# A decoder layer on one core: the cross attention's prologue in another order, and the reads of the shifted scores issued by SyncE

## What was changed

SyncE's list now issues both the writes and the reads: after the write of each odd head from the third on, it issues the reads of two earlier heads; ScalarE issues none of them any more. In the cross attention's prologue the keys come before the second batch's output projection, the queries of a batch right behind the turning of its rows, one key band is made in each batch's part, and the values (now in PSUM bank 0) between the second and the third batch's queries. GpSimd copies the first two query tiles once the first four queries are there, and it is TensorE, ahead of the first scores, that waits for the values.

```diff
--- before.py
+++ after.py
@@ -250,9 +250,26 @@
                 load_x(2)
                 for dst, src in ((wv[:], t["wv"]), (bvb[:], t["bv"].to_broadcast([P, P]))):
                     sp.dma_start(dst, src).then_inc(v_in, 16)
+                def read(h):
+                    sp.wait_ge(w_land[h % 4], 32 * (h // 4 + 1))
+                    if h == 2:
+                        sp.wait_ge(pp, HG)
+                    if h == 3:
+                        sp.wait_ge(pl, HG)
+                    if h == 4:
+                        sp.wait_ge(xe, B)
+                    if h >= RING:
+                        sp.wait_ge(s_neg, QB * (h - RING + 1))
+                    sp.dma_start(bd[:, h % RING, :, :].rearrange("p r j -> p (r j)"),
+                                 shifted(h)).then_inc(r_land[h % RING], 16)
+
                 sp.wait_ge(padz, 1)
-                for h in range(HEADS):
-                    write(h)
+                for h in range(HEADS + 2):
+                    if h < HEADS:
+                        write(h)
+                    if h >= 3 and h % 2:
+                        read(h - 3)
+                        read(h - 2)
                     if h == 7:
                         for dst, src in ((c["wf"][:], t["wf"]), (c["bf"][:], t["bf"].to_broadcast([P, D])),
                                          (c["bo"][:], t["bo"].to_broadcast([P, D])), (c["negc"][:], t["negc"]),
@@ -352,13 +369,6 @@
                     act.activation(probT[:, blk % 2, n % 4, :, :], psT[n % 2].rearrange("p (j i) -> p j i", j=QB),
                                    ACT.Exp, scale=-1.0).then_inc(s_exp, 1)
 
-                def read(h):
-                    act.wait_ge(w_land[h % 4], 32 * (h // 4 + 1))
-                    if h >= RING:
-                        act.wait_ge(s_neg, QB * (h - RING + 1))
-                    act.dma_start(bd[:, h % RING, :, :].rearrange("p r j -> p (r j)"),
-                                  shifted(h)).then_inc(r_land[h % RING], 16)
-
                 def first_high(m):
                     made, kind, it, bank = FIRST_STACKS[m]
                     high(m, made, kind, it % HG, bank)
@@ -403,26 +413,17 @@
                 first_high(3)
                 first_high(4)
                 pos_high(1)
-                read(0)
-                read(1)
                 pos_high(2)
                 row_pair(8)
                 pos_high(3)
                 row_pair(10)
                 for q in range(1, B):
                     rows_T(q)
-                read(2)
-                act.wait_ge(pl, HG)
-                read(3)
                 row_pair(12)
                 for s in range(N + LAG):
                     it, k = s // UNITS, s % UNITS
                     if k % 2 == 0 and EARLY + s // 2 < N // 2:
                         row_pair(EARLY + s // 2)
-                    if s > 2 and k % 8 in (0, 6):
-                        h = 2 * ((s + 10) // 8) + (k % 8 == 0)
-                        if h < HEADS:
-                            read(h)
                     if it + 2 < ITS and k in (1, 3):
                         kind = FOR_BD if k == 1 else FOR_Q
                         high(stack_no(it, kind), projection_no(it, FOR_Q), kind, (it + 2) % HG)
@@ -805,11 +806,14 @@
                                        c["bo"][:].rearrange("p (a d) -> p a d", a=1).to_broadcast([P, T, D]),
                                        ALU.add).then_inc(s["x1bo"], 1)
 
+                pool.wait_ge(s["q_stack"], HG)
+                bring_q(0, 0)
+                bring_q(0, 1)
                 pool.wait_ge(s["v2"], B)
-                pool.wait_ge(s["q_stack"], HG)
+                bring_v(0, 0)
                 pool.wait_ge(s["x1"], NT)
-                bring_q(0, 0)
-                for k in range(1, T):
+                residual(0)
+                for k in range(2, T):
                     bring_q(0, k)
                     bring_v(0, k - 1)
                     residual(k - 1)
@@ -855,6 +859,10 @@
                                    k2s[:].rearrange("p g b m -> p (g b) m").bitcast(F32), ACT.Identity,
                                    scale=c["negc"][:, 2 + r:3 + r]).then_inc(s["k_band"], 1)
 
+                def queries_high(*which):
+                    for n in which:
+                        query_high(n)
+
                 act.activation(rstd[:, 0:1], epsc[:], ACT.Sqrt).then_inc(s["warm"], 1)
                 act.wait_ge(s["warm"], 1)
                 att_T(0)
@@ -866,27 +874,26 @@
                 act.wait_ge(s["k_ps"], 1)
                 act.activation(k2h[:].rearrange("p g b m -> p g (b m)"), psum[:, 4:8, 0:B * M2], ACT.Identity,
                                scale=c["negc"][:, 1:2]).then_inc(s["k_high"], 1)
+                x1_T(0)
                 att_T(2)
+                key_band(0)
+                queries_high(0, 1)
+                root(1)
+                queries_high(2, 3)
                 att_T(3)
-                root(1)
-                x1_T(0)
-                for n in range(HG):
-                    query_high(n)
+                key_band(1)
+                x1_T(1)
+                queries_high(4, 5)
                 root(2)
-                x1_T(1)
-                key_band(0)
-                key_band(1)
-                query_high(HG)
-                query_high(HG + 1)
+                queries_high(6, 7)
+                key_band(2)
+                x1_T(2)
+                queries_high(8, 9)
                 root(3)
-                key_band(2)
-                query_high(HG + 2)
-                query_high(HG + 3)
+                queries_high(10, 11)
                 key_band(3)
-                for b in range(2, B):
-                    x1_T(b)
-                    for n in range(HG * b, HG * b + HG):
-                        query_high(n)
+                x1_T(3)
+                queries_high(12, 13, 14, 15)
 
                 def exp(b, u):
                     act.wait_ge(s["sub"], CU * b + u + 1)
@@ -985,28 +992,32 @@
                     v.scalar_tensor_tensor(q2s[:, n // HG, n % HG, :], psum[:, 4 + n % HG, :], SCALE2,
                                            q2h[:, n % 2, :].bitcast(F32), ALU.mult, ALU.add).then_inc(s["q_stack"], 1)
 
+                def query_stacks(*which):
+                    for n in which:
+                        query_stack(n)
+
                 sums(0)
-                sums(1)
                 hat(0)
                 v.wait_ge(s["k_high"], 1)
                 v.scalar_tensor_tensor(k2s[:].rearrange("p g b m -> p g (b m)"), psum[:, 4:8, 0:B * M2], 1.0,
                                        k2h[:].rearrange("p g b m -> p g (b m)").bitcast(F32), ALU.mult,
                                        ALU.add).then_inc(s["k_stack"], 1)
+                sums(1)
+                query_stacks(0, 1)
+                hat(1)
+                query_stacks(2, 3)
                 sums(2)
-                hat(1)
-                for n in range(HG):
-                    query_stack(n)
+                query_stacks(4, 5)
+                hat(2)
+                query_stacks(6, 7)
                 sums(3)
-                hat(2)
-                for n in range(HG, 2 * HG):
-                    query_stack(n)
-                hat(3)
-                for n in range(2 * HG, B * HG):
-                    query_stack(n)
                 v.wait_ge(s["v_ps"], 1)
                 for b in range(B):
-                    v.tensor_copy(v2o[:, b, :, 0:HD], psum[0:M2, bankO, b * D:(b + 1) * D]
+                    v.tensor_copy(v2o[:, b, :, 0:HD], psum[0:M2, 0, b * D:(b + 1) * D]
                                   .rearrange("m (h d) -> m h d", h=H)).then_inc(s["v2"], 1)
+                query_stacks(8, 9)
+                hat(3)
+                query_stacks(10, 11, 12, 13, 14, 15)
 
                 def shift(b, u):
 
@@ -1088,38 +1099,47 @@
                     pe.wait_ge(s["attT"], b + 1)
                     times(b, wide[:, b, :], c["wf"][:], s["y_ps"])
 
+                def queries(b):
+                    pe.wait_ge(s["x1T"], b + 1)
+                    for n in range(HG * b, HG * b + HG):
+                        if n >= HG:
+                            pe.wait_ge(s["q_stack"], n - HG + 1)
+                        pe.matmul(psum[:, 4 + n % HG, :], c["wq2"][:, n % HG, :], x1T[:, b, :], start=True,
+                                  stop=True).then_inc(s["q_ps"], 1)
+
+                def turn_x1(b):
+                    pe.wait_ge(s["x1"], T * (b + 1))
+                    turn(b, x1, b, s["x1T_ps"])
+
                 turn(0, attn, 0, s["attT_ps"])
                 turn(1, attn, 1, s["attT_ps"])
                 for b in range(B):
                     last = pe.transpose(psum[:, 4, b * M2:(b + 1) * M2], c["ctx"][:, b, :], ident[0:M2, 0:M2])
                 last.then_inc(s["cT_ps"], 1)
                 self_out(0)
-                self_out(1)
                 pe.wait_ge(s["cT"], 1)
                 for g in range(HG):
```

(27 more changed lines are left out.)

## The computation

```python
def _L0_attn_ref(x, ...):                  # self attention
    xn = (x - mu) * rsqrt(var + EPS) * gamma + beta
    q, k, val = (xn @ W + b for W, b in ...)           # (b, s, 16, 8)
    p = (pe @ Wpos).reshape(s, H, HD)
    AC = einsum('bihd,bjhd->bhij', q + u, k)
    BD = _relative_shift(einsum('bihd,jhd->bhij', q + v, p))
    attn = softmax((AC + BD) / sqrt(d), axis=-1)
    return einsum('bhij,bjhd->bihd', attn, val).reshape(b, s, d) @ Wf + bf

def _L0_xattn_ref(x1, x2, wq, wk, wv, wo, bo):   # cross attention, x2: (4, 77, 128)
    q, k, v = x1 @ wq.T, x2 @ wk.T, x2 @ wv.T          # split into 16 heads
    attn = softmax(einsum('bhnd,bhmd->bhnm', q, k) * SCALE, axis=-1)
    out = einsum('bhnm,bhmd->bhnd', attn, v)
    return out.transpose(0, 2, 1, 3).reshape(b, n, DIM) @ wo.T + bo

x = layernorm(x + _L0_attn_ref(x, ...))
x = layernorm(x + _L0_xattn_ref(x, ctx, ...))
x = layernorm(x + _L0_ffn_ref(x, ...))
```

## Where the time went without the edit

| what | before |
|---|---|
| median of 3 runs | 755.67 us (753.25 to 756.11) |
| the profiled execution: its time, and its span | 758.94 us, 757.2 us |
| granted TensorE clock, mean | 0.961 |
| busy share of the span | PE 91%, PEld 68%, DVE 78%, ACT 75%, POOL 46% |
| written to and read from device memory | 72.49 MB, 75.18 MB |
| first instruction of the cross attention block | 413.94 us |
| first scores matmul of its main loop | 454.93 us |

### Its profile

How to read it: one execution, slowest core, us unless ns; L and a number is a source line. 1 busy time by engine, 2 the same in 40 slices (tenths; PEclk the granted TensorE clock), 3 DMA queues, 4 the chain that set the end, 5 groups by cost and what they waited for, 6 DMA issues and landing times. The chain is left out here.

```text
span 757.2 us, 16529 instructions
## 1 busy us (share of the span) xinstructions
PE 691.7 (91%) x5708; PEld 512.2 (68%) x5708; DVE 592.8 (78%) x1471; ACT 568.8 (75%) x868; POOL 346.3 (46%) x357
## 2 busy tenths in 40 slices
PE   3879999999999999999988868999789999999993
PEld 1356666667666667666766637887668888888882
DVE  4666887887888878888885757886777888888887
ACT  3657877878888778788755467998388888888881
POOL 3436766777667777667887004215001022220100
PEclk9889999999999999999999898999789999999997
DMA  3799999999999999999970200000001100110001
GB/s 122 283 416 351 397 386 379 377 374 373 383 378 384 375 370 377 382 375 380 379 288 3 85 0 1 2 0 2 0 1 29 28 1 28 28 28 28 1 1 55
DMA packets 33362, 148.56 MB, mean 196 GB/s; under 512 B 5851, under 2 KB 12303, under 8 KB 16911
## 3 DMA queue, kind: packets, MB, share of 16 engines
q1 hardware_dynamic: 23215, 79.52, 27.4%
q10 hardware_dynamic: 10080, 68.16, 24.0%
HBM read 75.18 MB, written 72.49 MB: 195 GB/s over the span
## 5 line engine op out<-in xcount | busy, mean ns | idle before, releaser
L282 POOL TENSOR_SCALAR neg<-neg,nmax 128x512 f32<-128x512 f32 x128 | 214.4, 1675 | 98.2 <-DVE nmax L462 95.2
L462 DVE CUSTOM_DVE_ANT_0 neg<-psum,bd 128x512 f32<-128x512 f32 x256 | 175.3, 688 | 66.4 <-PE psum L614 64.5
L352 ACT ACTIVATE probT<-psum 128x512 f32<-128x512 f32 x256 | 150.7, 596 | 18.4 <-PE psum L622 16.1
L345 ACT ACTIVATE staged<-psum 128x1024 f32<-128x1024 f32 x121 | 124.4, 1028 | 53.4 <-PE psum L600 50.7
L622 PE MATMUL psum<-ident,neg 128*128 128x128 f32 x1024 | 154.8, 274 | 3.1 <-POOL neg L282 1.7
L622 PEld LDWEIGHTS psum<-ident,neg 128*128 128x128 f32 x1024 | 126.3, 141 | 31.1 <-issue 9.0
L614 PE MATMUL psum<-ksz,qus 128*128 128x512 f32 x256 | 135.6, 530 | 0.0
L1389 DVE TENSOR_TENSOR hl<-hf,hh 128x512 fp32r<-128x512 f32 x128 | 93.0, 758 | 22.1 <-ACT hh L1345 22.0
L1341 ACT ACTIVATE hf<-psum,b 128x512 f32<-128x512 f32 x128 | 88.6, 692 | 22.8 <-PE psum L1484 14.0
L1345 ACT ACTIVATE hh<-psum,b 128x512 fp32r<-128x512 f32 x128 | 87.6, 685 | 0.0
L600 PE MATMUL psum<-pos,qvs 32*128 32x512 f32 x256 | 65.3, 514 | 16.9 <-issue 10.4
(11 more groups left out here) (167 smaller groups left out, 1173.8 us busy)
## 6 DMA issues: line engine op xcount, KB each, us to landing
bd_rows<-staged SPq DMA_DIRECT2D x64, 1026.0 KB, 5.6
bd<-bd_rows ACTq DMA_DIRECT2D x64, 1024.0 KB, 7.8
bd_rows<-staged SPq DMA_DIRECT2D x64, 64.1 KB, 5.9
w<-in_w SPq DMA_DIRECT2D x16, 256.0 KB, 2.9
out<-final SPq DMA_DIRECT2D x4, 256.0 KB, 2.0
wst<-in_wst SPq DMA_DIRECT2D x1, 520.0 KB, 7.1
xr<-in_x SPq DMA_DIRECT2D x2, 256.0 KB, 5.4
xr<-in_x ACTq DMA_DIRECT2D x2, 256.0 KB, 8.7
```

What stands on the lines that cost most here:

```text
L282: pool.tensor_scalar(neg[:, n % NEGS, :], neg[:, n % NEGS, :], nmax[:, n % NEGS:n % NEGS + 1], None, ALU.subtract).then_inc(s_sub, 1)
L345: act.activation(staged[:, 2 * hp:2 * hp + 2, r, 1:ROW], psD, ACT.Copy).then_inc(s_row, 1)
L352: act.activation(probT[:, blk % 2, n % 4, :, :], psT[n % 2].rearrange("p (j i) -> p j i", j=QB), ACT.Exp, scale=-1.0).then_inc(s_exp, 1)
L462: v.tensor_tensor_reduce(neg[:, n % NEGS, :], psA[n % 2], bd[:, h % RING, n % QB, :], -SCALE, HUGE, ALU.add, ALU.min, nmax[:, n % NEGS:n % ...
```

## Expected

Self attention, with TensorE and DMA engines nearly always busy, was to keep its length; cross attention's prologue was on the path to the end. -3.5 + 1.1 - 2.5 = -4.9 us, so 755.7 - 4.9 = 750.8 us, range 747.0 to 757.0.

## Timing with the edit

Run time went down by 1.5%.

The changed kernel takes 745.41 us (median of 4 runs, 743.68 to 747.11) against 755.57 us for the kernel before (753.25 to 756.11) in the same session: a ratio of 0.9851, with a 95% interval from 0.9822 to 0.9881. Another session repeats it: there the same kernel came out at 0.9864 (0.9833 to 0.9895).

The account below looks back on a forecast made before the run.

Parts of the forecast that it names:

- the tail of the prologue: Cross attention, last queries' end to first scores: making tiles and values earlier removes the 3.5 us between them.
- the values' return to its middle: Cross attention's prologue: the values' 1.1 us of TensorE, taken from the tail, come back in the middle, +1.1 us.
- the stalls there: Cross attention's prologue, third batch's queries: of a 3.70 us TensorE stall and slow queries, 2.5 us gained.
- a prologue that stands on the path to the end: Cross attention's prologue is an engine-to-engine chain; nothing of the main loop starts before it ends; -4.9 us in sum.
- That self attention keeps its length: Self attention: TensorE and DMA stay busy, so freeing ScalarE of the reads ends no wait that counts; no change.
- The feared loss: Self attention: one queue for writes and reads costs 0.16 us per head, 10 us, giving 761 us; slower given 0.14.

## Review

### Why the forecast had the direction right and half the size

The forecast was 750.8 us, 4.9 us less than before, as a sum of three terms: the tail of the prologue (-3.5), the values' return to its middle (+1.1) and the stalls there (-2.5). Measured were 745.41 us, 10.2 us less. The mechanism, a prologue that stands on the path to the end, was right. The step that failed is the list of terms: the stretch from the prologue's first matmul to its first queries, and self attention, were put at nothing, and the runs and traces show 2.8 to 4.3 us in the one and 2.1 us in the other.

The main cause of the gain is the cross attention's prologue: with its order alone changed the kernel is 8.3 us faster (ratio 0.9891, 0.9853 to 0.9928), and with the reads alone moved 2.1 us (0.9972, 0.9952 to 0.9992).

**The tail was right.** The forecast counted 3.5 us between the end of the last queries and the first scores, where values, copies and the first query tile stood one behind the other. By the traces, from the start of the last queries to the first scores it went from 7.18 to 3.14 us where both ran at the full clock: 4.0 us. With the values alone put back to the end in the changed kernel, the 7.18 us were back, and the kernel took 750.58 us, 0.9918 of the kernel before, where the changed kernel took 0.9851 and 0.9864 in two sessions.

**The cost of the values was wrong.** The forecast charged 1.1 us for them in the middle. They cost nothing there: the 1.04 us fall into a time in which TensorE would have waited 0.80 us for ScalarE's copy of the turned rows, and the next queries start at the same distance with and without them. Work that moves from a chain into a time in which its engine waits is not to be charged there.

**The stalls shrank about as forecast, but the time was not saved where they stood.** The forecast took 2.5 us from the stall of 3.70 us ahead of the third batch's queries and from the low clock behind it. The stretch in which they stand, from the first to the last queries, barely moved: 19.63 us before, 19.05 after. TensorE's idle time in it did fall, from 5.55 to 3.18 us (the stretch less its busy time), and its granted clock rose from 0.91 to 1.00. But about 3.5 us of work came in from the two ends: a turn, two batches' output projections and the values. The two stretches in the windows view, before and after (start and end, length, busy time of TensorE, its weight loads, VectorE, ScalarE and GpSimd with counts, granted clock, DMA share, GB/s):

```profile
428.12:447.75 19.63, 14.08 (x37) 6.38 (x37) 13.18 (x36) 14.50 (x21) 0.00 (x0) 0.91 0.00 1
```

```profile
417.95:437.00 19.05, 15.87 (x65) 8.91 (x65) 17.41 (x58) 15.58 (x24) 2.77 (x4) 1.00 0.00 1
```

By the rows it is ScalarE's list that sets the length: for each batch it has a copy of turned rows, four high parts, a square root and a key band, and the batches after follow each other at 6.2 to 6.7 us. No run tried this apart. These are ScalarE's rows between the second and the third batch in the trace after:

```profile
423.97 0.60 ACT L846 ACTIVATE x2T<-psum 128x512 f32<-128x512 f32 x1
425.78 0.69 ACT L852 ACTIVATE q2h<-psum,c_negc 128x512 fp32r<-128x512 f32 x1 [1.22 <-PE psum L1107]
426.64 0.69 ACT L852 ACTIVATE q2h<-psum,c_negc 128x512 fp32r<-128x512 f32 x1 [0.17 <-PE psum L1107]
427.23 0.29 ACT L842 ACTIVATE rstd<-mv,epsc 128x4 f32<-128x4 f32 x1
427.50 0.69 ACT L852 ACTIVATE q2h<-psum,c_negc 128x512 fp32r<-128x512 f32 x1
428.36 0.69 ACT L852 ACTIVATE q2h<-psum,c_negc 128x512 fp32r<-128x512 f32 x1 [0.17 <-PE psum L1107]
428.94 1.32 ACT L858 ACTIVATE k2z<-k2h,c_negc 128x1232 fp32r<-128x1232 f32 x1
430.16 0.58 ACT L846 ACTIVATE x2T<-psum 128x512 f32<-128x512 f32 x1
```

**The front was missed.** The first queries start 14.14 us after the block's first matmul before and 9.88 us after, 4.3 us that are in no term of the forecast. The eight traces scatter with the clock: where the block's first eight matmuls took 1.06 us, the old order shows 14.14 us and the new one 9.88 to 11.18; where they took 1.43 to 1.94, 12.21 and 8.95 to 9.39. Like with like the front gave 2.8 to 4.3 us. Before, VectorE summed two batches ahead of normalising the first, and TensorE had two batches' turns and output projections in its list ahead of turning the first batch's rows, though those waited for ScalarE. So the first batch's rows, normalised by 423.36 (the first row below, before), were turned only at 426.75. Now the keys come earlier, and these rows are normalised by 416.04 (the second row, after) and turned at 416.26; the next wait is for the split keys.

```profile
422.24 1.12 DVE L972 TENSOR_SCALAR x<-y,mv,rstd 128x128 f32<-128x128 f32 x4
```

```profile
414.92 1.12 DVE L979 TENSOR_SCALAR x<-y,mv,rstd 128x128 f32<-128x128 f32 x4
```

The forecast read the end of the prologue and not its beginning, where the diff changed three engines' lists. The front and the middle were not tried apart from each other. That the front's gain stays while the tail's goes was tried: with the values alone put back to the end in the changed kernel the first queries still start after 9.39 us, and that kernel is still 6.2 us faster than before (4.1 to 8.3); less the 2.1 us of the reads this leaves about 4 us for front and middle. Together, 4.0 us at the tail, 0.6 in the middle, 2.8 to 4.3 at the front and 2.1 from the reads make 9.5 to 11.0, beside the 10.2 measured.

**That self attention keeps its length was right for the steady part and wrong for the first heads.** From the ninth unit to the prologue it takes 353.8 us whichever queue issues the reads (353.75 before, 353.85 after; of the eight traces only one stands off, 355.10 with the reads on ScalarE's queue), so ridding ScalarE of 0.52 us of issuing per read saved nothing there. By the traces the 2.1 us lie ahead of it: from the first to the ninth unit the two traces with the reads on ScalarE's queue took 15.49 and 13.83 us, the four with them on SyncE's queue behind the writes 11.37 to 14.21, 12.9 in the mean. In these first heads TensorE still waits for single transfers, and their order differs. The landing times of the writes of heads 4 and 5, counted from their issue, were before (two queues; minimum, median, maximum):

```profile
L239 SPq DMA_DIRECT2D bd_rows<-staged x2: 538/546/554, 35.4 to 36.7; - x2
...
DMA to landing us min/median/max: 10.5/12.6/14.7
```

after, with the reads of heads 2 and 3 behind them in the same queue:

```profile
L239 SPq DMA_DIRECT2D bd_rows<-staged x2: 542/552/563, 33.4 to 34.8; - x2
...
DMA to landing us min/median/max: 8.7/9.8/11.0
```

and with these reads ahead of them in one queue (the second of two sessions):

```profile
L239 SPq DMA_DIRECT2D bd_rows<-staged x2: 545/554/564, 36.4 to 37.7; - x2
...
DMA to landing us min/median/max: 11.8/12.7/13.5
```

The other traces repeat this: the second of the two writes landed after 14.7 us in both traces with the reads on the other queue, after 10.9 to 11.1 in all four with the reads behind, and after 13.5 and 14.0 with the reads ahead. ScalarE may not overwrite the staging buffers until these writes have landed. It waited for that 1.0 and 0.8 us in the first two, not at all in the four, and 3.7 and 0.4 in the last two. Before, TensorE waited for ScalarE in turn, and its granted clock stood at 0.50 in the next stretch, the lower of its two levels; after, it stayed at 1.00. The window from 54 to 58 us before (columns as above):

```profile
54.00:58.00 4.00, 4.00 (x12) 2.42 (x11) 0.72 (x3) 2.34 (x4) 0.00 (x0) 0.50 1.02 318
```

and after:

```profile
54.00:58.00 4.00, 4.00 (x53) 3.15 (x52) 3.19 (x10) 3.15 (x5) 3.17 (x2) 1.00 1.00 348
```

The fall of the clock is no sure consequence, though: with the reads alone moved no wait for rows was in the trace, and the clock of this window was 0.50 all the same; in another execution of the changed kernel it was 0.82. So one pair of traces showed 4.1 us from the first to the ninth unit where the runs show 2.1. That the earlier landing is what brings the 2.1 us is likely and not shown: with the reads of heads 2 and 3 put ahead of the writes the kernel took 749.27 us beside 746.53 without that, and the intervals of the two overlap.

The Trainium skill says under DMA: Bandwidth & Descriptors, "Queues, rings and completion order", that a DMA engine with work from several queue rows takes turns between them, a packet from one and then from the next. The landing times agree, though no trace here shows the packets: beside the reads of the other queue the second of these writes landed after 14.7 us, ahead of them in one queue after 11.0. The Trainium skill says under TensorE: Matmul & The Clock Gate, "Part 1: The HAM clock gate", that the clock falls when the engine has been idle. The traces agree only in part: before, TensorE was busy for 1.44 of the 4 us ahead of the window at 0.50, but in the changed kernel it was busy for 2.01 of 4 us from 46 to 50 and kept 1.00, and with the reads alone moved for 2.99 and 2.78 of 4 from 46 and from 50 us, and fell to 0.50.

**The feared loss did not come.** The forecast's strongest way to the other side was that writes and reads in one queue cost every head 0.16 us, 10 us in all. The steady part lost nothing: 353.75 us before and 353.85 after, at 378 GB/s from 200 to 300 us in both.

### What to carry to other kernels

In a prologue of many engines, ask for each engine's list what stands ahead of the first piece that the next stage needs, at the front as well as at the tail. Where another engine's list sets the pace of the middle, clearing a stall there saves little by itself, but it makes room: work taken off the front and the tail is free where it fills a time in which its engine waits. Where the DMA engines are full, a transfer that gates the pipeline lands earlier ahead of later ones in the same queue than beside them in another (11.0 against 14.7 us here); what that is worth in time has to be measured, and here it is not settled.

### What the runs showed of the hardware that was not expected

An issue of a DMA by ScalarE lay within the activation that ran, here and at the other reads near it: ScalarE before, near 206 us, issues for 0.52 us while it stages for 1.03 us, and goes on without a gap.

```profile
206.24 1.03 ACT L345 ACTIVATE staged<-psum 128x1024 f32<-128x1024 f32 x1 [0.85 <-PE psum L600]
206.30 0.52 ACTq L359 DMA_DIRECT2D bd<-bd_rows  x1
207.16 1.20 ACT L352 ACTIVATE probT<-psum 128x512 f32<-128x512 f32 x2
```

The granted clock differs between executions of the same code by enough to move a stage by microseconds: the last queries of the changed kernel took 5.40 us in one profiled execution (granted clock 0.68) and 3.70 us in the other (1.00), and its first eight matmuls of the prologue 1.06 us (1.00) and 1.89 us (0.52).
